# Per-query maxima of the first attention: block transpose and DMAs over DRAM in place of TensorE and ScalarE, and a lead of eight key tiles

## The edit

The unit's maxima no longer pass through TensorE and ScalarE. VectorE writes them in a packed 128x32 tile and transposes it in 32x32 blocks; one DMA stores the result in DRAM scratch, and, after a wait for it, two DMAs bring the rows into `QE`. These stand in SyncE's queue behind the query stacks of the iteration. `AHEAD` goes from 5 to 8, so `LEAD` from 11 banks to 17. VectorE now makes all remaining maxima of a unit and `negated` ahead of `normalize`.

```diff
-AHEAD = 5
+AHEAD = 8
 LEAD = 2 * AHEAD + 1
...
-        AM = sb("amax", [P, TPC, P], f32r)
+        AM = sb("amax", [P, 2, 2, 2, TPC], f32r)
+        AMT = sb("amaxT", [P, 2, 32], f32r)
...
+            def max_rows(u):
+                sp.wait_ge(s["nm_ready"], u + 1)
+                sp.wait_ge(s["stack_set"], 6)
+                rows = ys[(u % 2) * 32:(u % 2) * 32 + 32, :].rearrange("r (x b) -> (r x) b", b=32)
+                sp.dma_start(rows, AMT[:, u % 2, :].bitcast(f32)).then_inc(s["mx_out"], 16)
+                sp.wait_ge(s["mx_out"], 16 * (u + 1))
+                for h in range(2):
+                    sp.dma_start(QE[u % 2][64 * h + 32:64 * h + 34, :].bitcast(f32).rearrange("l (t i b) -> l t i b", i=4, b=32),
+                                 rows.rearrange("(i z h l t) b -> z h l t i b", i=4, h=2, l=2, t=TPC)[0, h]).then_inc(qe_in[u % 2], 16)
...
             query_stack(0, QE[0], qe_in[0])
...
+            max_rows(0)
             for u in range(UNITS):
...
                     query_stack(u + 2, QM[u % 2], qm_in[u % 2])
+                if u + 1 < UNITS:
+                    max_rows(u + 1)
...
-            def max_rows(u):
-
-                act.wait_ge(s["qe_done"], u + 1)
-                act.activation(QE[u % 2][32:48, :], ring(qexp_slot(u))[32:48, :], ACT.Copy)
-                act.activation(QE[u % 2][96:112, :], ring(qexp_slot(u))[96:112, :], ACT.Copy).then_inc(s["ring_out"], 1)
...
             def negated(u):
                 dve.wait_ge(s["mxr_done"], 32 * (u + 1))
                 step(dve.tensor_reduce(nm[:, :], mq[:, :, :], AX.X, ALU.max, negate=True))
-                if u >= 1:
-                    dve.wait_ge(s["qe_done"], u)
-                nmv = nm[:, :].rearrange("p (t h) -> p t h", h=2)
-                step(dve.tensor_copy(AM[:, :, 32::64], nmv))
-                dve.tensor_tensor(AM[:, :, 33::64], nmv, AM[:, :, 32::64].bitcast(f32), ALU.subtract).then_inc(s["nm_ready"], 1)
+                if u >= 2:
+                    dve.wait_ge(s["mx_out"], 16 * (u - 1))
+                nmv = nm[:, :].rearrange("p (t h) -> p h t", h=2)
+                hi, lo = AM[:, 0, :, 0, :], AM[:, 0, :, 1, :]
+                step(dve.tensor_copy(hi, nmv))
+                step(dve.tensor_tensor(lo, nmv, hi.bitcast(f32), ALU.subtract))
+                dve.transpose(AMT[:, u % 2, :].bitcast(f32), AM[:, :, :, :, :].rearrange("p z h l t -> p (z h l t)").bitcast(f32)).then_inc(s["nm_ready"], 1)
...
                 if more:
-                    maxes(u + 1, AHEAD, AHEAD + 3)
-                if more:
-                    maxes(u + 1, AHEAD + 3, AHEAD + 8)
+                    maxes(u + 1, AHEAD, 16)
+                    negated(u + 1)
                 if u >= 1:
                     normalize(u - 1)
...
-                if more:
-                    maxes(u + 1, AHEAD + 8, 16)
-                    negated(u + 1)
                 if u + 2 < UNITS:
                     maxes(u + 2, 0, AHEAD)
...
-            def with_max(u):
-
-                pe.wait_ge(s["nm_ready"], u + 1)
-                bank = ring(qexp_slot(u))
-                ring_free(qexp_slot(u))
-                for t in range(TPC):
-                    ins = pe.matmul(bank[:, t * P:(t + 1) * P], AM[:, t, :], IDR[:, :], start=True, stop=True)
-                ins.then_inc(s["qe_done"], 1)
...
-                    if k == 13 and u + 1 < UNITS:
-                        with_max(u + 1)
...
                 if u + 1 < UNITS:
-                    pe.wait_ge(s["ring_out"], qexp_slot(u + 1) + 1)
-                    pe.wait_ge(qe_in[(u + 1) % 2], 80 * ((u + 1) // 2 + 1))
+                    pe.wait_ge(qe_in[(u + 1) % 2], 112 * ((u + 1) // 2 + 1))
```

More of the change, by code:

```diff
@@ L82, in build_tower @@
         KST = sb("kstack", [P, PAIRS, T], f32r)
-        IDR = sb("identr", [P, P], f32r)
         QMS = sb("qmax", [P, 2, CT], f32r)
@@ L159, in build_tower @@
             khi_ready qlo_ready klo_ready vals_ready stack_set kpair0_in xb_ready mxp_done
-            mxr_done nm_ready qe_done st_done av_done xev_ready dsum_done on_ready
+            mxr_done nm_ready mx_out st_done av_done xev_ready dsum_done on_ready
             wo_done y_ready xh4_ready t5_done tT_ready gl_done cw_ready cT_done cT_ready acc0_done
@@ L167, in build_tower @@
             ot_done ring_out ln_stats ln_rstd gpm_ready ones_ready kept hx_ready rec_ready rank_done slot_ready xs_zero sc_in xs_in0 xs_in1
-            wc_ready ys_out gate_sig drv_ready drv_act identr_ready c2_ready gs_ready wex_in""".split()
+            wc_ready ys_out gate_sig drv_ready drv_act c2_ready gs_ready wex_in""".split()
         s = {n: sem(n) for n in names}
@@ L200, in unit_slots @@
             late = 2 * (u >= PAIRS and u % PAIRS == 0)
-            return 2 * TILES + (u >= 1) + late + (u + 1 < UNITS)
+            return 2 * TILES + (u >= 1) + late
         def first_slot(u):
-            return 1 + sum(unit_slots(v) for v in range(u))
+            return sum(unit_slots(v) for v in range(u))
         def dsum_slot(u):
@@ L211, in score_slot @@
             late = u >= PAIRS and u % PAIRS == 0
-            extra = (u >= 1 and k > 3) + (late and k > 10) + (late and k > 12) + (u + 1 < UNITS and k > 13)
+            extra = (u >= 1 and k > 3) + (late and k > 10) + (late and k > 12)
             return first_slot(u) + 2 * k + h + extra
@@ L221, in projected_slot @@
             return score_slot(u, 12, 1) + 1 if u < UNITS else first_slot(UNITS) + 2
-        def qexp_slot(u):
-            return 0 if u == 0 else score_slot(u - 1, 13, 1) + 1
         def ring(r):
@@ L416, in _ @@
                 pool.memset(KST[r, :, :].bitcast(f32), 1.0).then_inc(s["stack_set"], 1)
-                pool.wait_ge(s["stack_set"], 2 * g + 1)
+                pool.wait_ge(s["stack_set"], 3 * g + 1)
                 pool.memset(QMS[r, :, :].bitcast(f32), 0.0).then_inc(s["stack_set"], 1)
-                pool.wait_ge(s["stack_set"], 2 * g + 2)
+                pool.wait_ge(s["stack_set"], 3 * g + 2)
+                pool.memset(QES[r, :, :].bitcast(f32), 0.0).then_inc(s["stack_set"], 1)
+                pool.wait_ge(s["stack_set"], 3 * g + 3)
             pool.wait_ge(s["gpm_ready"], 1)
@@ L592, in projected @@
                 act.activation(S[4][:, ch(q)], ring(projected_slot(q)), ACT.Copy).then_inc(s["ring_out"], 1)
-            max_rows(0)
             for u in range(UNITS):
@@ L611, in _ @@
                         projected(u // PAIRS - 1)
-                    if k == 13 and u + 1 < UNITS:
-                        max_rows(u + 1)
             weighed(UNITS - 1)
@@ L734, in _ @@
             step(dve.memset(DEC[:, :], 0.0))
-            step(dve.memset(AM[:, :, :].bitcast(f32), 0.0))
+            step(dve.memset(AM[:, :, :, :, :].bitcast(f32), 0.0))
             dve.wait_ge(s["w_vec"], 32)
@@ L797, in _ @@
                 mixed(c)
-            dve.wait_ge(s["w_misc"], 32)
-            dve.tensor_copy(IDR[:, :], ID[:, :]).then_inc(s["identr_ready"], 1)
             dve.wait_ge(s["h_ready"], CHUNKS)
@@ L1290, in _ @@
             pe.wait_ge(s["w_ffn"], 32)
-            pe.wait_ge(s["identr_ready"], 1)
             pe.wait_ge(s["h1_ready"], CHUNKS)
@@ L1309, in _ @@
                 if c == 1:
-                    pe.wait_ge(s["stack_set"], 4)
+                    pe.wait_ge(s["stack_set"], 6)
                     pe.wait_ge(qm_in[0], 80)
@@ L1363, in dsum @@
                 ins.then_inc(s["dsum_done"], 1)
-            def with_max(u):
-                pe.wait_ge(s["nm_ready"], u + 1)
-                bank = ring(qexp_slot(u))
-                ring_free(qexp_slot(u))
-                for t in range(TPC):
-                    ins = pe.matmul(bank[:, t * P:(t + 1) * P], AM[:, t, :], IDR[:, :], start=True, stop=True)
-                ins.then_inc(s["qe_done"], 1)
             pe.wait_ge(s["vals_ready"], CHUNKS)
             pe.wait_ge(s["klo_ready"], CHUNKS)
-            with_max(0)
             pe.wait_ge(qm_in[1], 80)
@@ L1380, in _ @@
                 max_scores(m)
-            pe.wait_ge(s["ring_out"], qexp_slot(0) + 1)
-            pe.wait_ge(qe_in[0], 80)
+            pe.wait_ge(qe_in[0], 112)
             for u in range(UNITS):
```

## The program it belongs to

```python
# _L0_ffn_ref, 4 sequences folded into 2048 tokens
q = (x @ Wq + bq).reshape(b, s, H, HD)
k = (x @ Wk + bk).reshape(b, s, H, HD)
v = (x @ Wv + bv).reshape(b, s, H, HD)
scores = jnp.einsum('bqhd,bkhd->bhqk', q, k) / jnp.sqrt(jnp.float32(HD))
attn = jax.nn.softmax(scores, axis=-1)
o = jnp.einsum('bhqk,bkhd->bqhd', attn, v).reshape(b, s, d) @ Wo + bo
h = _layernorm(x + o, ln1_g, ln1_b)
```

## Baseline

| what | value |
|---|---|
| median of 3 runs | 986.65 us (982.5 to 987.68) |
| profiled execution, its own time | 981.67 us |
| its span | 979.9 us |
| granted TensorE clock, mean | 0.829 |
| busy: PE, DVE, ACT, POOL | 76%, 73%, 46%, 21% |
| chain that ended last | PE 55%, DVE 27%, POOL 8% |

### One profiled run, no edit

One profiled execution on the slowest core, in us unless ns is written; L12 is line 12 of the kernel. 1 busy time (PEld: TensorE's weight loads), 2 busy tenths in 40 slices (PEclk: granted clock), 3 DMA queues, 4 the chain that ended last, 5 costly groups with the idle time before them and its releaser, 6 DMA issues.

```text
span 979.9 us, 15520 instructions
## 1 busy us (share of the span) xinstructions
PE 743.8 (76%) x5603; PEld 402.5 (41%) x5603; DVE 713.3 (73%) x2241; ACT 454.8 (46%) x873; POOL 202.2 (21%) x173
## 2 busy tenths in 40 slices
PE   0631967799999999999999852961826568777997
PEld 0220434343334333443433542960524555554453
DVE  4879655799999999999995151426499999633566
ACT  1400512168888888889888611740301224323000
POOL 6899131000000000100000023027013304404000
PEclk9965886679999999999999955985756566759999
DMA  3502101381110000000000003111000000010000
GB/s 109 178 4 37 33 1 24 70 222 43 26 24 19 17 18 17 17 18 18 22 21 1 1 16 89 34 41 32 1 1 1 2 2 1 2 43 1 11 12 21
DMA packets 23164, 30.65 MB, mean 31 GB/s; under 512 B 5376, under 2 KB 16912, under 8 KB 22032
## 3 DMA queue, kind: packets, MB, share of 16 engines
q1 hardware_dynamic: 21552, 26.52, 10.5%
q0 software_dynamic: 1536, 3.15, 1.1%
HBM read 16.60 MB, written 5.11 MB: 22 GB/s over the span
## 4 chain that ended last, share of the span: by engine, by line
PE 55%; DVE 27%; POOL 8%; issue 4%; ACT 2%; DMA 2%; SPq 1%; ACTq 0%; DVEq 0%; POOLq 0%
PE banks L1338 13%; PE banks L1325 11%; PE banks L1663 6%; PE banks L1282 5%; DVE s_mq L852 4%; DVE s_scratch L757 3%; DVE s_normed L1113 3%; DVE s_normed L1119 3%; PE banks L1475 2%; PE banks L1484 2%; POOL s_normed L398 2%; PE banks L1249 2%; DVE s_w_rwkv L1108 2%; DVE s_w_rwkv L1116 2%; DVE s_w_rwkv L1122 2%
## 5 line engine op out<-in xcount | busy, mean ns | idle before, releaser
L852 DVE TENSOR_REDUCE s_mq<-banks 128x1 f32<-128x512 f32 x512 | 316.4, 682 | 21.9 <-PE banks L1282 20.3
L1282 PE MATMUL banks<-s_kstack,s_qmax 64*128 64x512 f32 x512 | 202.4, 477 | 9.9 <-DMA s_kstack<-s_scratch 3.9
L602 ACT ACTIVATE s_probs<-banks 128x512 f32<-128x512 f32 x344 | 185.8, 597 | 34.2 <-PE banks L1325 21.9
L1325 PE MATMUL banks<-s_qexp,s_kstack 64*128 64x512 f32 x512 | 191.1, 455 | 0.4
L1325 PEld LDWEIGHTS banks<-s_qexp,s_kstack 64*128 64x128 f32 x512 | 78.3, 187 | 107.3 <-ACT s_probs L602 62.5
L1207 PE MATMUL banks<-s_ident,s_scratch 128*128 128x128 f32 x160 | 35.3, 385 | 102.3 <-DVE s_scratch L757 49.7
L1338 PE MATMUL banks<-s_probs,s_vals 128*32 128x256 f32 x1376 | 110.6, 394 | 1.6 <-ACT s_scratch L577 0.3
L602 ACT ACTIVATE s_scratch<-banks 128x512 f32<-128x512 f32 x168 | 90.8, 597 | 15.4 <-PE banks L1325 9.4
L1282 PEld LDWEIGHTS banks<-s_kstack,s_qmax 64*128 64x128 f32 x512 | 82.9, 192 | 27.0 <-DVE s_mq L852 19.2
L1207 PEld LDWEIGHTS banks<-s_ident,s_scratch 128*128 128x128 f32 x160 | 26.1, 196 | 111.6 <-POOL s_scratch L473 34.4
L433 POOL TENSOR_TENSOR s_scratch<-s_scratch,s_normed 128x512 f32<-128x512 f32 x3 | 3.9, 1283 | 297.0 <-ACT s_scratch L592 297.0
(11 more groups left out here) (274 smaller groups left out, 1301.6 us busy)
## 6 DMA issues: line engine op xcount, KB each, us to landing
s_scratch<-in_moe_w SPq DMA_DIRECT2D x2, 2048.0 KB, 9.7
s_vals<-in_gp SPq DMA_DIRECT2D x2, 1024.0 KB, 8.1
s_kstack<-s_scratch SPq DMA_DIRECT2D x12, 128.0 KB, 4.7
slots_in<-in_zrow SPq DMA_DIRECT2D x1, 1472.0 KB, 45.0
slots_out<-s_scratch SPq DMA_DIRECT2D x11, 128.0 KB, 1.8
s_scratch<-in_pe SPq DMA_DIRECT2D x1, 1024.0 KB, 5.1
s_qmax<-s_qhi SPq DMA_DIRECT2D x16, 64.0 KB, 2.0
s_qmax<-s_qlo SPq DMA_DIRECT2D x32, 32.0 KB, 2.0
```

The costliest lines, as they stand in the source:

```text
L602: act.activation(prob(m)[:, h, :], ring(score_slot(u, k, h)), ACT.Exp, scale=HD ** -0.5).then_inc(s["ring_out"], 1)
L852: dve.tensor_reduce(mq[:, 2 * t + h, kq:kq + 1], mbank(m), AX.X, ALU.max).then_inc(s["mxr_done"], 1)
L1282: pe.matmul(mbank(m), QM[u % 2][head_rows(h), t * P:(t + 1) * P], KST[head_rows(h), u % PAIRS, kq * CT:(kq + 1) * CT], start=True, stop=Tr ...
L1325: pe.matmul(ring(r), KST[head_rows(h), u % PAIRS, k * P:(k + 1) * P], QE[u % 2][head_rows(h), :], start=True, stop=True, tile_position=(64 ...
```

## Expected

VectorE was taken to stay the attention's floor, TensorE in lockstep. Terms: -7 us over the units, -1 at the start, +3.6 at the end, about -4.5 us, giving 982 us, range 971 to 992.

## Measured

Change in run time: -0.41%.

| what | before | after |
|---|---|---|
| median of 20 runs | 984.99 us (979.35 to 987.68) | 979.92 us (975.06 to 983.05) |
| ratio to before | | 0.9959, 95% interval 0.9942 to 0.9975 |
| profiled execution, its own time / span | 981.67 / 979.9 us | 979.06 / 977.1 us |
| granted clock, mean | 0.829 | 0.82 |

The time fell by 4.0 us by the ratio and by 5.1 us by the medians, near the 4.5 us of the forecast. The two traces, whose executions lie 2.6 us apart, say that these are not the microseconds that were forecast.

What follows compares the result with a forecast made beforehand.

Steps and rivals of the forecast that it cites:

- what a unit gains: Attention units: 0.9 us idle less 0.2 left over less 0.25 for a transpose, 0.45 us each, 7 us over 15 units.
- The transpose: New VectorE work in each attention unit: estimated at 0.25 us with its gap, from a small neighbour's 174 ns.
- VectorE's idle time ahead of the reductions: In each attention unit VectorE idles some 0.9 us for TensorE; most should close, 0.2 us left over.
- the tail: End of the attention: six more exp of 0.6 us have no reduction beside them, 3.6 us slower.
- the start: Start of the attention: the lead no longer waits for four matmuls, 1 us faster.
- The round trip over DRAM is hidden: In a unit: maxima ready near tile 9, and three landings of 2 us or so fit before tile 16.
- the danger to the slower side: Stack for the maxima, wanted at tile 7.5: if 1.5 us late in 14 units, 21 us more, 1003 us.

## Review

### Why the number was right and the reasons for it mostly were not

**The main cause of the gain is two 1 us zero fills on GpSimd, in the layer ahead of the attention.** The change needs them to clear the rows that its DMAs don't write. One of them falls between two 7 us fills of the key stack, during which VectorE's 16 normalizations (a tensor with two scalar columns, from SBUF to SBUF) do not get through: they take 15.6 us instead of 21.6. With the fills alone, added to the kernel before, the time was 978.76 us, ratio 0.9954, against 0.9959 for the whole change. With the whole change but the new fills put last, so that the two long fills lie 1 us apart again, it was 985.69 us, ratio 1.0011 (0.9991 to 1.0031). The prediction had no term for the fills, though they stand in the diff; it looked only at the stretch that the change is about.

**What holds VectorE is the fill.** With the kernel before made to start its fills after the normalizations, these took 8.0 us and the kernel 972.19 us against 982.33, ratio 0.9856. The trace files the held time as busy: the longest of these instructions is 7,052 ns before the change, the shortest 313, and no idle time of VectorE stands ahead of any of the 16.

The Trainium skill, "SBUF — State Buffer", section "SBUF: two separate sides", says that VectorE and GpSimd share a port pair as an exclusive lock: a VectorE instruction in a two-port mode is shut out for the whole of a GpSimd instruction that started first, and one with two SBUF inputs only by a GpSimd instruction that reads SBUF. The traces agree as far as fills go, which only write: one normalization lasts 7,052 ns beside a fill of 6.96 us, while beside such a fill a tensor-by-tensor instruction took its usual 0.67 us. No run here isolates a GpSimd instruction that reads. That the normalizations run in a two-port mode is no row of these traces. The Trainium skill, "VectorE: DVE Perf Modes", section "The perf-mode tier table", puts that operation in float32 from SBUF at 2x and tensor by tensor at 1x.

**Right in size, and in part by luck: what a unit gains.** The forecast said that, with four matmuls and two ScalarE copies gone and a transpose added, VectorE stays the floor and a unit gets 0.45 us shorter. From the first score to the last unit's query stack being sent, 14 units, it was 22.15 us a unit before (310.1 / 14) and 21.69 after (303.6 / 14): 0.46 us. The transpose took 0.21 us, for which 0.25 were forecast. The first score to the last maxima is 11.4 us shorter: 3.7 of it are six reductions done earlier, 7.7 the shorter units, for which 7 were forecast.

But the terms did not come as they were summed. VectorE's idle time ahead of the reductions was to close by 0.7 us a unit and closed by 0.35 (11.5 us in 11 units to 7.7). In a unit that nothing disturbs, around 270 us, it went from 0.5 to 0.2 us, and the 32 reductions themselves filled 19.9 us in four pieces before and 19.4 in two after: VectorE's longer runs gave about as much as the idle time did, and the forecast had no term for them. The new order also made TensorE wait for VectorE five times, up to 1.2 us, where before it never waited over 0.3. Behind two of these waits its clock fell from 2.4 to 1.2 GHz for about 4 us, and those two units took 23.4 us where the same units take 21.95 with the clock held, in the kernel with the fills put last. That kernel's trace gives 21.50 us a unit, 0.65 us less than before. So 0.46 is the figure of one trace, and its nearness to the forecast is partly chance.

**Right, and a little large: the tail.** Six more exps with no reduction beside them were forecast at 3.6 us; last maxima to last score grew by 2.7 (23.2 to 25.9).

**Wrong: the start.** "The round trip over DRAM is hidden" holds in the units, but not ahead of the first. The forecast put the start at 1 us less, beside the lead, as the four matmuls go. That did not come: from the first maxima to the first bank of the lead it took 3.1 us before and 3.2 after, where TensorE waited for a key stack. And first maxima to first score went from 8.8 to 18.9 us. 3.7 of the 10.1 us are the six reductions, the other 6.4 a new wait: the store of the maxima stood in SyncE's queue behind ten key-stack transfers (ready 185.2, sent 196.8), took 4.3 us to land in that traffic where 1.4 us is the median, and TensorE waited 6.2 us. With the three transfers put ahead of the key stacks the kernel took 973.5 us, ratio 0.9882. So this term, 7.4 us off, ate what the units gave: -7.7 + 2.7 + 6.4 = +1.4 us in the attention. (With the fills put last and the clock held it is -1.9 us: 356.7 us against 358.6.) A gain of 6 us elsewhere then set the sum back near the forecast. Two errors of opposite sign made the number, and that they nearly cancel is luck.

**Did not come: the danger to the slower side,** that the query stack for the maxima comes late now that it is wanted at tile 7.5. TensorE's weight loads waited for it once, 0.5 us.

**The longer lead earns its tail.** With the lead of eleven banks in the changed kernel it took 988.75 us, ratio 1.0035, against 979.92 us with the lead of seventeen: the same wait for the rows, with six fewer reductions in it, and TensorE stopped at tile 10 for VectorE's division of a unit's output by its sums, 6.6 us in all against 1.0.

**Open, with a lead:** the end of the program, from the last score on, is 2.1 us longer after the change (432.1 from 430.0), with no instruction changed there. In the seven profiled kernels it lies between 430.0 and 435.8 us, and the longest belongs to a kernel whose attention was that of before. It goes with the granted clock. In the 40 us that begin 330 us behind the last score, the mean clock was 0.95 in the kernel with 430.0 us, 0.91 in the next (430.8), 0.85 to 0.87 in the four from 432.1 to 433.7, and 0.78 in the one with 435.8. What makes it rise earlier or later there no run tells. It is also why one trace of each kernel cannot settle two microseconds: of 21 executions of the kernel before, the two fastest (979.71 and 979.87 us) had a mean clock of 0.83, and the slowest (987.07) 0.822.

### What to carry to other kernels

When a change moves a large stage by little, compare the traces from time zero by anchors (first start, last start of a line) and not only inside the stage that was edited: every instruction of the diff counts, also a fill that no one waits for. Look at the spread of one line's durations, min against max: here an engine held by another was filed as busy, not as waiting. Before a term of a forecast is called right by one pair of traces, look whether the granted clock was the same in both. A transfer that must be quick belongs ahead of the bulk in its queue, at the first unit above all, where there is no work behind which to hide.

### Not expected of the hardware

- A GpSimd fill of 16 partitions x 8192 float32 took 6.9 us and held one of VectorE's tensor-with-scalars instructions from SBUF for all of it (max 7,052 ns, min 313), and not tensor-by-tensor (0.67 us) or scalar-tensor-tensor ones (0.75 us). One microsecond more between two such fills was worth 6.
- The same small store of 128 x 32 float32 to DRAM landed in 1.4 us as a rule, and in 4.3 us behind ten transfers of 128 and 256 KB.
- TensorE's granted clock fell from 2.4 to 1.2 GHz for about 4 us behind two of five waits of 1.0 to 1.2 us in one trace, and behind none of the same five in another.
